# Sum and difference of neighbouring pixels both on GpSimd in the last stage

### What does this kernel compute?

```python
# layer 0: Haar transform along w and h, a 64x64 matrix on each of the four parts, and back
x = x + idwt(mix(dwt(_gn(x)), w_LL, w_LH, w_HL, w_HH, biases))
# layer 1: cosine transform in 2D, 2 x 32 x 32 modes mixed by weights, and back
x_dct = _dct1_2d(_gn(x))
low = einsum('bixy,ioxy->boxy', x_dct[:, :, :32, :32], weights1)
high = einsum('bixy,ioxy->boxy', x_dct[:, :, -32:, :32], weights2)
x = x + _dct1_2d(zeros with low and high put in)
# along w, the Haar transform is
lo = (xp[..., 0] + xp[..., 1]) * S;  hi = (xp[..., 0] - xp[..., 1]) * S
```

### What does the change do?

GpSimd makes the sum, then the difference, of each step, and signals once after the second. VectorE no longer makes sums. TensorE and the loads wait for the one signal. Tiles and the order of all else stay.

```diff
--- before.py
+++ after.py
@@ -713,8 +713,7 @@
         ps_h = [ctx.enter_context(nc.psum_tensor(f"ps_h{i}", [P, 512], F32)) for i in range(2)]
 
         loaded = [sem(f"x_loaded{i}") for i in range(RAW)]
-        lo_ready = sem("lo_ready")
-        hi_ready = sem("hi_ready")
+        lohi_ready = sem("lohi_ready")
         mixed = sem("mixed")
         f_in = [sem(f"f_in{i}") for i in range(2)]
         h_done = sem("h_done")
@@ -743,8 +742,7 @@
         def _(sp):
             def load(n):
                 if n >= RAW:
-                    sp.wait_ge(lo_ready, n - RAW + 1)
-                    sp.wait_ge(hi_ready, n - RAW + 1)
+                    sp.wait_ge(lohi_ready, n - RAW + 1)
                 sp.dma_start(raw[n % RAW][:, :, :, :].rearrange("p r a w -> p (r a w)"), x[n, :, :])\
                   .then_inc(loaded[n % RAW], 16)
 
@@ -769,19 +767,12 @@
                 if n >= LOHI:
                     pool.wait_ge(mixed, n - LOHI + 1)
                 v = raw[n % RAW]
-                pool.tensor_tensor(lohi[n % LOHI][:, 1, :, :], v[:, :, 0, :], v[:, :, 1, :],
-                                   ALU.subtract).then_inc(hi_ready, 1)
+                for s, op in enumerate((ALU.add, ALU.subtract)):
+                    ins = pool.tensor_tensor(lohi[n % LOHI][:, s, :, :], v[:, :, 0, :], v[:, :, 1, :], op)
+                ins.then_inc(lohi_ready, 1)
 
         @block.vector
         def _(dve):
-            def low(n):
-                dve.wait_ge(loaded[n % RAW], 16 * (n // RAW) + 16)
-                if n >= LOHI:
-                    dve.wait_ge(mixed, n - LOHI + 1)
-                v = raw[n % RAW]
-                dve.tensor_tensor(lohi[n % LOHI][:, 0, :, :], v[:, :, 0, :], v[:, :, 1, :],
-                                  ALU.add).then_inc(lo_ready, 1)
-
             def take(n, part):
                 b, p = n // CHUNKS, 2 * n + part // 2
                 r, at = PARTS[part]
@@ -793,15 +784,12 @@
                                                    bias3[:, 0, b:b + 1], hi[p % 2][:, at, :], ALU.add, op)
                 ins.then_inc(taken, 1)
 
-            low(0)
             for w in range(1, WAVES, 2):
                 dve.wait_ge(h_done, w + 1)
                 for out, in_ in waves(0, w):
                     ins = dve.tensor_copy(out, in_)
                 ins.then_inc(g_ready_dve, 1)
             for n in range(STEPS):
-                if n + 1 < STEPS:
-                    low(n + 1)
                 for h in range(3):
                     take(n, h)
 
@@ -852,8 +840,7 @@
                 along_h(0, w)
             for n in range(STEPS):
                 b, k = divmod(n, CHUNKS)
-                pe.wait_ge(lo_ready, n + 1)
-                pe.wait_ge(hi_ready, n + 1)
+                pe.wait_ge(lohi_ready, n + 1)
                 mix(n, 0)
                 mix(n, 1).then_inc(mixed, 1)
                 if k == 0 and b % 2 == 0:
```

### What did one profiled run look like?

The page is one execution under the profiler, slowest core; times in us unless marked ns, Lnnn a source line. Parts: engine busy times, 40 slices in busy tenths (PEclk is TensorE's granted clock), DMA queues, the critical chain, the costliest instruction groups (busy, mean ns, idle before and its releaser), DMA issues.

```text
span 1586.8 us, 49193 instructions
## 1 busy us (share of the span) xinstructions
PE 1355.2 (85%) x22290; PEld 1045.6 (66%) x22290; DVE 1283.6 (81%) x1736; ACT 511.0 (32%) x780; POOL 369.8 (23%) x160
## 2 busy tenths in 40 slices
PE   4679898989898989944539999999999899998887
PEld 3457576767676767644537777777777677776665
DVE  7999999999999999641115778888788677789998
ACT  1134343435353525310102333333333333332222
POOL 0000000000000000020023544444553344344442
PEclk9999999999999999976858999999999899999999
DMA  7666656665656576769645989999999888989997
GB/s 252 224 213 215 216 205 222 213 227 213 216 207 221 213 266 221 287 224 333 218 173 216 378 337 379 382 373 369 356 372 385 311 344 340 374 346 391 383 386 321
DMA packets 69761, 457.08 MB, mean 288 GB/s; under 512 B 7856, under 2 KB 16176, under 8 KB 17328
## 3 DMA queue, kind: packets, MB, share of 16 engines
q1 hardware_dynamic: 65920, 440.43, 74.5%
q10 hardware_dynamic: 3632, 13.51, 2.8%
HBM read 311.30 MB, written 142.61 MB: 286 GB/s over the span
## 4 chain that ended last, share of the span: by engine, by line
PE 30%; DVE 13%; issue 4%; DMA 2%; ACT 1%; DVEq 0%; SPq 0%; ACTq 0%
PE ps_o L834 20%; DVE ot L792 7%; PE ps_o L844 6%; DVE lohi L782 6%; PE ps_h L821 3%; DMA xr<-x 1%; ACT hi L885 1%; PE ps_o L821 1%; DMA f<-f_scr 0%; SPq L753 0%; DVEq L790 0%; DVEq L698 0%; ACTq L884 0%; SPq L747 0%; DVEq L780 0%
## 5 line engine op out<-in xcount | busy, mean ns | idle before, releaser
L834 PE MATMUL ps_o<-lohi,wlh 128*128 128x256 f32 x2048 | 489.6, 393 | 47.9 <-DVE lohi L782 26.9
L792 DVE SCALAR_TENSOR_TENSOR ot<-ps_o,bias,hi 128x256 f32<-128x256 f32 (+1 forms) x768 | 382.4, 570 | 127.9 <-ACT hi L885 127.4
L834 PEld LDWEIGHTS ps_o<-lohi,wlh 128*128 128x128 f32 x2048 | 387.4, 194 | 141.8 <-DVE lohi L782 59.1
L772 POOL TENSOR_TENSOR lohi<-xr 128x1024 f32<-128x1024 f32 x128 | 340.0, 2661 | 523.8 <-DMA xr<-x 448.9
L885 ACT ACTIVATE hi<-ps_o,bias 128x256 f32<-128x256 f32 (+1 forms) x384 | 214.3, 671 | 494.6 <-PE ps_o L844 494.6
L782 DVE TENSOR_TENSOR lohi<-xr 128x1024 f32<-128x1024 f32 x128 | 244.1, 1907 | 16.7 <-DMA xr<-x 16.6
L422 PEld LDWEIGHTS ps_gram<-lh 128*64 128x64 f32 x6144 | 201.9, 146 | 65.3 <-issue 30.8
L422 PE MATMUL ps_gram<-lh 128*64 128x65 f32 x6144 | 214.8, 231 | 33.7 <-DVE lh L348 19.0
L348 DVE TENSOR_TENSOR lh<-t 128x1024 f32<-128x1024 f32 x192 | 226.7, 1222 | 9.8
L340 DVE TENSOR_TENSOR t<-lh 128x1024 f32<-128x1024 f32 x172 | 202.4, 1218 | 8.1 <-DMA lh<-xt 7.9
L574 ACT ACTIVATE lh<-ps_x 128x512 f32<-128x512 f32 x120 | 132.2, 1101 | 173.9 <-PE ps_x L453 167.1
(11 more groups left out here) (79 smaller groups left out, 726.8 us busy)
## 6 DMA issues: line engine op xcount, KB each, us to landing
xr<-x SPq DMA_DIRECT2D x128, 1024.0 KB, 8.9
out<-ot SPq DMA_DIRECT2D x128, 1024.0 KB, 5.9
lh<-xt SPq DMA_DIRECT2D x86, 1024.0 KB, 4.9
raw<-xt SPq DMA_DIRECT2D x42, 1024.0 KB, 4.9
lh<-weights SPq DMA_DIRECT2D x16, 2048.0 KB, 12.9
spec_scr<-spec SPq DMA_DIRECT2D x8, 512.0 KB, 7.0
sq<-spec_scr ACTq DMA_DIRECT2D x16, 256.0 KB, 7.2
f_scr<-fo ACTq DMA_DIRECT2D x64, 64.0 KB
```

Source lines behind the costliest of these rows:

```text
L772: pool.tensor_tensor(lohi[n % LOHI][:, 1, :, :], v[:, :, 0, :], v[:, :, 1, :], ALU.subtract).then_inc(hi_ready, 1)
L792: ins = dve.scalar_tensor_tensor(ot[n % OUT][:, r, a, :], ps_o[p % PAIRS][:, at, 0, :], bias3[:, 0, b:b + 1], hi[p % 2][:, at, :], ALU.add ...
L834: ins = pe.matmul(ps_o[p % PAIRS][:, 2 * bank:2 * bank + 2, s, :], wlh3[:, b, s, :], lohi[n % LOHI][:, s, 4 * h + 2 * bank:4 * h + 2 * ban ...
```

### How fast was the old version?

| what | value |
|---|---|
| time, median of 3 runs | 1583.43 us (1580.89 to 1592.38) |
| profiled execution | 1588.59 us, its span 1586.8 us |
| TensorE matmuls busy | 1355.2 us (85%) |
| VectorE busy | 1283.6 us (81%) |
| ScalarE busy | 511.0 us (32%) |
| GpSimd busy | 369.8 us (23%) |
| DMA, whole span | 457.08 MB, mean 288 GB/s |

### Did it help?

Run time went up by 1.2%.

The changed kernel takes 1602.15 us (median of 4 runs, 1597.46 to 1604.49) against 1582.16 us of the kernel before on the same chip: a ratio of 1.012, 95% interval 1.0085 to 1.0155. It is slower by about 1.2%, and the whole interval lies above 1. The profiled executions stand 9 us apart, less than the medians: spans of 1595.6 us after and 1586.8 us before.

What follows compares the result with a forecast made beforehand. The prediction took transfers, then TensorE, to bound the third stage. To 1583.43 us it added 5 us, kept from 38 us of added latency, giving 1588 us, range 1568 to 1614.

Steps and rivals of the forecast that it cites:

- the likeliest class: Whole kernel: a time within 1% of the kernel before, given chance 0.50.
- The stage is held by transfers first and TensorE second: Third stage: DMA engines busy 0.97 and 0.95, 5.6 us of transfers a step; TensorE's matmuls 140.15 of 150 us.
- Most of it is absorbed in shorter queues; I keep 5 us: Third stage: with transfers at 0.95, most of the 38 us of added latency disappears, leaving 5 us.
- Pure latency: Loop over four input tiles: 1.2 us more from landing to full tile costs 0.3 us a step, 38 us in all.
- GpSimd would not set the pace: Third stage: GpSimd needs 4.7 to 4.8 us a step with two passes, under the step's 5.4 us, but nearly full.
- The prediction's step of 5.4 us: Third stage: roughly 690 us for 128 steps, 5.4 us each.
- The pair: Sum and difference before the change: they start together, stretch each other and take about 3.5 us; two passes in a row 4.7.
- VectorE was not the limit: Third stage before the change: VectorE waited 94.7 us for ScalarE's tiles; the change removes about 2.1 us of sums a step.
- stores released earlier: Third stage: VectorE, free of sums, combines and releases stores a little earlier; no size given.
- TensorE's wait for the sum changes its name to GpSimd: TensorE's weight loads: the 50.1 us wait for the sum becomes a wait for GpSimd rather than going away.
- The prediction's way to the other side: GpSimd starts late sums at once, TensorE's 50 us waits halve, time about 1560 us; faster by over 1% had chance 0.16.

### Why was the prediction right on the way and the range, and wrong on what bounds the stage?

The prediction was 1588 us within 1568 to 1614, with an even chance for a change within 1%; measured were 1602.15 us, 1.2% slower. The direction and the range of 46 us held; the likeliest class didn't. The direction came from the right mechanism, a longer way from landing to a full tile, but the loss of 17 to 20 us was three to four times the 5 us that the prediction kept for it, because it had the wrong limit for the stage.

**The main cause.** GpSimd makes sum and difference one after the other, so a landed input tile becomes a product later: 4.81 us from landing to full tiles in the last quarter of the steps against 3.61 before. That way lies in a closed loop, in which the load of step n + 4 is issued behind the store of step n. The loop took 22.7 us in place of 21.8 for four steps. Part of these 0.9 us comes from two stretches at TensorE's lower clock; without the turns that overlap them a step still lost 0.11 us there. It is shown by three runs. With six input tiles in place of four the changed kernel took 1538.6 us and the kernel before 1541.95: the difference of about 20 us was gone. And with GpSimd's work unchanged but signalled by halves of the rows, so that TensorE starts earlier, the four-tile kernel took 1583.5 us beside 1584.7 of the kernel before.

**"The stage is held by transfers first and TensorE second" was the step that failed.** It was read from DMA engines busy 0.95 to 0.97 of the time at 372 to 377 GB/s. Between 1400 and 1520 us the kernel before moved 385 GB/s at a busy share of 1.00; with six tiles the changed kernel moved 417 GB/s at the same share, and TensorE was busy in all of the 120 us. So the busy share didn't show a limit on what the DMA engines move. The stage was bound by the latency of its loop over four tiles. The loads count there, as the largest part (8.7 to 9.0 us of about 22), but as latency and not by their rate. TensorE, with 4.9 us a step, was the next limit.

**"Most of it is absorbed in shorter queues; I keep 5 us" was the term mis-sized.** Pure latency was priced at 38 us (1.2 us over four steps, 0.3 us a step), and the timed loss was 17 to 20 us, half of it. In the last quarter the tile was full 1.20 us later after landing, and the load landed 0.39 us faster; that much was absorbed as predicted. In the steps from 12 to 95 landing to full tiles took 4.78 us before and 5.48 changed, only 0.70 more, since there VectorE's sum often stood behind its other work; the wait from a full tile to its first product fell from 0.83 to 0.49 us. As measured, those steps were level (5.94 and 5.93 us) and the last quarter lost 0.25 us each. But the lower TensorE clock fell unevenly: 23.9 us of it in the kernel before between the first product and step 96, against 13.7 in the changed kernel, and in the last quarter's steps none against 6.8. With the turns beside such stretches left out, a step lost 0.11 us in the last quarter and 0.13 us ahead of it, 14 to 17 us over the stage by this estimate.

**GpSimd would not set the pace: right.** Its two passes took 2.35 us each, 4.7 a step, and with six tiles a step took about 4.9 us with them. The prediction's step of 5.4 us was too short as a mean, though: it counted the stage from about 890 us, while its first product starts at 839.7 us of the span; 128 steps in 747 us are 5.8 each. Its 5.4 us also stood beside 5.6 us for the transfers of a step, which a stage held by transfers can't undercut.

**The pair took about 3.5 us before: right for the last quarter** (3.54 us from GpSimd's start to both full). What is behind it is that the difference and the sum block each other. In this case's runs the one that begins later waits: VectorE's sum took a median of 2.12 us in the kernel before and 1.216 us where it began first, with GpSimd's pass then at 3.195 us in place of 2.36. That fits the Trainium skill, "SBUF — State Buffer", section "Who interferes with whom": a VectorE instruction with two SBUF inputs contends with a GpSimd instruction that reads SBUF, and the order of issue decides who blocks. VectorE's combination, with one input in PSUM and the other in SBUF, isn't affected by it: 570 ns on average before and 575 after, while GpSimd's busy time rose from 369.8 to 669.3 us. In the last quarter of the kernel before, the sum mostly ended 1.08 us after the difference (22 of 26 steps), so the two already ran nearly in a row, and the change put a GpSimd pass of 2.35 us in the place of those 1.08 us.

**"VectorE was not the limit" was right of the kernel before.** Six input tiles made it 43 us faster with VectorE's work unchanged. It doesn't follow that taking the sums off VectorE is worth nothing. Giving GpSimd a second pass while VectorE keeps its sum cost 72 us (1656.8 us), the whole change 17 to 20. So relieving VectorE is worth some 50 us once GpSimd has two passes; how much of that is the blocking between the two was not measured. The gain that the prediction named, stores released earlier, didn't show in the last quarter: first product to store took 8.53 us before and 8.54 changed.

**TensorE's wait for the sum changes its name to GpSimd: right.** Its weight loads waited 50.1 us for VectorE's sum before and 67.6 us for GpSimd after, between 1000 and 1570 us. The prediction's way to the other side, by which this wait shrinks by half and the time falls to about 1560 us, did not come.

### What carries over to other kernels?

Where a load is issued behind the store of a few steps ago, list the parts of the loop (issue to landing, landing to ready, product, eviction, store) and look for a wait in them for something outside the loop. The sum divided by the number of tiles is the step in any case. If no part holds such a wait, as here with four tiles (GpSimd began 0.07 us after a landing), time added between landing and first use costs up to its share, however idle the engine that spends it; here it was about half. If one does, as with six tiles (4.01 and 4.58 us), the loop has slack. A DMA share of 0.95 doesn't prove a wall; another tile or two shows it: here two more took 2.8% off the kernel before and 4.0% off the changed one. Work moved to a slower engine can be repaid by signalling it in the pieces in which its reader takes it: by halves, the changed kernel took 1583.5 us in place of 1602.15.

### What did the runs show of the hardware beside that?

GpSimd's passes are also lengthened while TensorE does the transform along h, 128 matmuls of 64x32 weights and 64 columns in 2.3 us, whose weights are read from SBUF with a stride. In the changed kernel the 24 passes that overlap it by 1.5 us or more took 3.98 us on average, the 217 that don't touch it 2.36, though VectorE made no sums. ScalarE's 128x256 evictions of the difference half took 1.46 us on average where they overlap it and 0.47 elsewhere. One such place in the changed kernel (timeline; start us, us, engine line, op, tiles, shapes, count):

```profile
1140.13 8.43 POOL L771 TENSOR_TENSOR lohi<-xr 128x1024 f32<-128x1024 f32 x3 [0.99 <-DMA xr<-x]
...
1143.93 2.33 PE L809 MATMUL ps_h<-table,f 64*32 64x64 f32 x128
1144.03 2.69 ACT L872 ACTIVATE hi<-ps_o,bias 128x256 f32<-128x256 f32 x3 [4.30 <-PE ps_o L832]
```

ScalarE's three evictions take 2.69 us there and 1.42 us in the step before. The Trainium skill, "SBUF — State Buffer", section "Who interferes with whom", has contention on the shared port of VectorE and GpSimd alone; the traces here differ, and what in those matmuls slows the others (their reads, their number or their writes to PSUM) was not tried.
